# The Mamba stage of a vision tower: decays in PSUM by 512 columns, states written out, the next unit's preparation spread over the states

## The edit

The three blocks of a state are scanned one by one, 512 columns each, and their decays are written by the ACT into two PSUM banks that are used in turn. The product with C of a state follows its own three scans at once, and C has one PSUM bank. B goes through the ring of two general banks. All loops over states are written out. The preparation of unit n+1 is spread over the states of unit n by a fixed table on all engines, as are the projection and the normalisation of the first half over the last unit's states. The step size's last addition and its product with u move from the DVE to the POOL. The Silu of z, which the ACT took from PSUM right at its projection, is now a copy there and a Silu in place later: at state 8 of unit n the ACT does the three Silus of u of unit n+1 and the three of z of unit n. u, dt, dtu and the split rows of B and C are doubled, and the gate has three buffers.

```diff
...
+        u = [sb(f"mam_u{i}", [P, CI, HTOK]) for i in range(2)]
+        gate = [sb(f"mam_gate{i}", [P, CI, HTOK]) for i in range(3)]
...
-        da = [sb(f"mam_da{i}", [P, CI, HTOK]) for i in range(2)]
...
-        b_bank = bank("mam_b_ps")
-        c_bank = [bank(f"mam_c_ps{i}") for i in range(2)]
+        da_bank = [bank(f"mam_da{i}") for i in range(2)]
+        c_bank = bank("mam_c_ps")
...
+        C_AT, PROJ_AT, DT_AT, Z_AT, BURST_AT = {2: 0, 3: 1, 4: 2}, 9, {10: (0, 1), 11: (2,)}, {12: 0, 13: 1, 14: 2}, 8
+        CONV_AT, BC_AT, SOFT_AT, LOG_AT, SUM_AT = {3: 0, 4: 1, 5: 2}, 10, {12: 0, 13: 1, 14: 2}, {13: 0, 14: 1, 15: 2}, {5: 0, 7: 1}
...
 # POOL
+            def step_size(m, c):
+                i = m % 2
+                pool.wait_ge(log_ready, CI * m + c + 1)
+                pool.wait_ge(max_ready, CI * m + c + 1)
+                nc.gpsimd.tensor_tensor(dt[i][:, c, :], dt1[:, c, :], dte[:, c, :], ALU.add).then_inc(dt_ready, 1)
...
+                nc.gpsimd.tensor_tensor(dtu[i][:, c, :], dt[i][:, c, :], u[i][:, c, :], ALU.mult).then_inc(dtu_ready, 1)
+            def drive(s):
+                n = s // NS
+                pool.wait_ge(dtu_ready, CI * (n + 1))
+                pool.wait_ge(b_ready, s + 1)
+                if s >= 2:
+                    pool.wait_ge(scanned, CI * (s - 1))
+                nc.gpsimd.tensor_tensor(dbu[s % 2][:, :, :], dtu[n % 2][:, :, :], b_sb[s % 2][:, :].unsqueeze(1).broadcast_to([P, CI, HTOK]),
+                                        ALU.mult).then_inc(dbu_ready, 1)
...
+            for s in range(N * NS):
+                n, k = s // NS, s % NS
+                drive(s)
+                if n + 1 < N and k in LOG_AT:
+                    step_size(n + 1, LOG_AT[k])
...
 # ACT
+            def decays(s):
+                n, k = s // NS, s % NS
+                for c in range(CI):
+                    q = CI * s + c
+                    if k == 0:
+                        act.wait_ge(dt_ready, CI * n + c + 1)
+                    if q >= 2:
+                        act.wait_ge(scanned, q - 1)
+                    nc.scalar.activation(by_image(da_bank[q % 2][:, :])[:, :, 1:SEQ], by_image(dt[n % 2][:, c, :])[:, :, 1:SEQ], ACT.Exp,
+                                         scale=decay[:, c, k:k + 1]).then_inc(da_ready, 1)
...
+            for s in range(N * NS):
+                n, k = s // NS, s % NS
+                decays(s)
+                if k == BURST_AT:
+                    if n + 1 < N:
+                        silu_u(n + 1)
+                    silu_z(n)
+                    nc.scalar.preload_act_table_set("natural_log_exp_and_others")
+                for use in uses(n, k):
+                    if use[0] == "dt":
+                        softplus_parts(use[1], use[2])
+                    elif use[0] != "out":
+                        evacuate(use)
+                if s + 2 < N * NS:
+                    evacuate(("b", 0, s + 2))
+                if n + 1 < N and k in LOG_AT:
+                    log(n + 1, LOG_AT[k])
...
 # PE
+            def spread_c(s):
+                n = s // NS
+                need(pe, hc_ready, s)
+                nc.tensor.matmul(c_bank[:, :], pick[:, NS + s % NS, :], bc3[n % 2][:, :], start=True, stop=True).then_inc(c_full, 1)
...
+            for s in range(N * NS):
+                spread_c(s)
+                for use in uses(s // NS, s % NS):
+                    prepare(use)
+                if s + 2 < N * NS:
+                    spread_b(s + 2)
+                if s:
+                    add(s - 1)
...
 # DVE
-                scan(0, 0)
-                with dve.Fori(0, NS // 2 - 1) as i:
-                    for j in range(2):
-                        scan(i * 2 + 1 + j, 1 - j)
-                        times_c(i * 2 + j, j)
...
+            def scan(s, c):
+                q = CI * s + c
+                dve.wait_ge(da_ready, q + 1)
+                if c == 0:
+                    dve.wait_ge(dbu_ready, s + 1)
+                    need(dve, hc_ready, s - 1)
+                nc.vector.tensor_tensor_scan(state[s % 2][:, c, :], da_bank[q % 2][:, :], dbu[s % 2][:, c, :], 0.0, ALU.mult, ALU.add).then_inc(scanned, 1)
...
+            for s in range(N * NS):
+                n, k = s // NS, s % NS
+                for c in range(CI):
+                    scan(s, c)
+                times_c(s)
+                if k == 0 and n:
+                    gated_y(n - 1)
+                if n + 1 < N:
+                    if k in CONV_AT:
+                        convolve(n + 1, CONV_AT[k])
+                    if k == BC_AT:
+                        thirds(n + 1)
+                    if k in SOFT_AT:
+                        softplus(n + 1, SOFT_AT[k])
+                else:
+                    if k == 1:
+                        add_out(0, (0, 1))
...
```

More of the change, by code:

```diff
@@ L386, in mamba @@
     units = [(hh, d) for hh in range(2) for d in range(2)]
+    N = len(units)
     with ctx:
@@ new lines, in mamba, with uses @@
+        CONV_AT, BC_AT, SOFT_AT, LOG_AT, SUM_AT = {3: 0, 4: 1, 5: 2}, 10, {12: 0, 13: 1, 14: 2}, {13: 0, 14: 1, 15: 2}, {5: 0, 7: 1}
+        def uses(n, k):
+            m, out = n + 1, []
+            if m < N:
+                if k == 0 and m % 2 == 0:
+                    out += [("xT", m, i) for i in range(2)]
+                if k == 1:
+                    out += [("xd", m, i) for i in range(2)]
+                if k in C_AT:
+                    out += [("c", m, C_AT[k])]
+                if k == PROJ_AT:
+                    out += [("proj", m, 0)]
+                if k in DT_AT:
+                    out += [("dt", m, c) for c in DT_AT[k]]
+                if k in Z_AT:
+                    out += [("z", m, Z_AT[k])]
+            if n == 2 and k in SUM_AT:
+                out += [("sum", 0, SUM_AT[k])]
+            if n == 3 and k in (1, 2):
+                out += [("out", 0, 2 * k - 2), ("out", 0, 2 * k - 1)]
+            return out
@@ L439, in mamba @@
-        setup = sem("mam_setup")
+        w_sem = [sem(f"mam_w_in{i}") for i in range(3)]
+        setup, zeros_set, pick_ready = sem("mam_setup"), sem("mam_zeros_set"), sem("mam_pick_ready")
         decay_ready = sem("mam_decay_ready")
[L441 to L445, removed]
+        conv_ready, u_ready, z_ready = sem("mam_conv_ready"), sem("mam_u_ready"), sem("mam_z_ready")
@@ L465, in _ @@
             nc.gpsimd.memset(xpad[:, :, :, 0:3], 0.0).then_inc(setup, 1)
[L466 to L473, removed]
-                    for j in range(2):
[L476 to L488, removed]
+            pool.wait_ge(setup, 3)
@@ L490, in _ @@
+            for c in range(CI):
+                step_size(0, c)
+            for s in range(N * NS):
[3 more added lines that the diff above has]
+                    step_size(n + 1, LOG_AT[k])
+                if n == 3 and k == 3:
+                    rstd(1)
+                if n == 3 and k == 7:
+                    rstd(2)
+            rstd(3)
+            rstd(4)
         @block.scalar
@@ L492, in _, with evacuate @@
             step = Steps(act, act_steps)
+            def evacuate(use):
+                name, m, i = use
+                ring.wait_full(act, use)
+                src = ring.bank(use)
+                if name == "xT":
+                    ins = nc.scalar.copy(xT[:, i, :], src[0:HD2, :])
+                elif name == "xd":
+                    ins = nc.scalar.activation(xd[:, i, :], src[0:HD2, :], ACT.Identity, bias=b_bm[:, 2 * (m % 2) + i:2 * (m % 2) + i + 1])
+                elif name == "c":
+                    if i == 0 and m:
+                        act.wait_ge(conv_ready, CI * m)
+                    x_t = xpad[:, i, :, 3:PAD] if m % 2 == 0 else xpad[:, i, :, PAD - 1:2:-1]
+                    ins = nc.scalar.copy(x_t, by_image(src[:, :]))
+                elif name == "z":
+                    ins = nc.scalar.copy(gate[m % 3][:, i, :], src[:, :])
+                elif name == "proj":
+                    ins = nc.scalar.copy(bc[:, :], src[0:44, :])
+                elif name == "sum":
+                    ins = nc.scalar.copy(sumT[:, i, :], src[0:HD2, :])
+                elif name == "b":
+                    if i >= 2:
+                        act.wait_ge(dbu_ready, i - 1)
+                    ins = nc.scalar.copy(b_sb[i % 2][:, :], src[:, :])
+                    ins.then_inc(b_ready, 1)
+                    act.wait_ge(b_ready, i + 1)
+                    act.sem_inc(ring.free(use), 1)
+                    return
+                ins.then_inc(ring.free(use), 1)
@@ new lines, in softplus_parts @@
+            def softplus_parts(m, c):
+                use = ("dt", m, c)
+                ring.wait_full(act, use)
+                if m:
+                    act.wait_ge(dt_ready, CI * m)
+                if m >= 2:
+                    act.wait_ge(da_ready, CI * NS * (m - 1))
+                step(nc.scalar.activation(dte[:, c, :], ring.bank(use)[:, :], ACT.Abs, bias=cst[:, c, 5:6]))
```

(225 more changed lines are left out.)

212 lines of the change are left out of this document (67 added, 145 removed).

## The computation

```python
def step(h, inp):                       # _mamba, scanned over the tokens of an image
    dA_t, dBu_t, C_t = inp
    h = dA_t * h + dBu_t
    y = jnp.einsum('bdn,bn->bd', h, C_t)
    return (h, y)
...
u = jax.nn.silu(xconv)                  # 384 channels
dt = jax.nn.softplus(dtx @ dt_w.T + dt_b)
dA = jnp.exp(dt[..., None] * A)         # A: 384 channels x 16 states
dBu = dt[..., None] * Bm[:, :, None, :] * u[..., None]
...
y = ys.transpose(1, 0, 2) + u * Dp
y = y * jax.nn.silu(z)
return y @ out_w.T
...
out_f = _mamba(x_f, *mparams)
out_b = jnp.flip(_mamba(jnp.flip(x_b, axis=1), *mparams), axis=1)
mo = (out_f + out_b) @ bm_out_w.T + bm_out_b
```

## Where the time went without the edit

| what | before |
|---|---|
| median of the runs | 2696.96 us |
| the profiled execution, its own time | 2694.92 us |
| its span in the profile | 2693.1 us |
| mean granted TensorE clock | 0.884 |
| DVE busy, whole span | 1610.2 us (60%) |
| PE busy, whole span | 2146.5 us (80%) |
| first scan starts, last scan starts | 203.9 us, 803.8 us |
| scans (64), busy | 326.2 us, mean 5101 ns, 3325 to 6564 ns |
| products with C (64) | 1720 to 1748 ns each |
| dBu on the POOL (64), busy | 243.1 us, mean 3805 ns |
| decays on the ACT (192), busy | 119.5 us, mean 686 ns |

### One profiled run, no edit

One profiled execution on the slowest core, in us unless ns is written; L12 is line 12 of the kernel. 1 busy time (PEld: TensorE's weight loads), 2 busy tenths in 40 slices (PEclk: granted clock), 3 DMA queues, 4 the chain that ended last, 5 costly groups with the idle time before them and its releaser, 6 DMA issues. The chain is left out here.

```text
span 2693.1 us, 37536 instructions
## 1 busy us (share of the span) xinstructions
PE 2146.5 (80%) x13796; PEld 1340.1 (50%) x13796; DVE 1610.2 (60%) x2657; ACT 860.2 (32%) x1328; POOL 597.0 (22%) x498
## 2 busy tenths in 40 slices
PE   5855746647463899999784999999999999996496
PEld 4721212212121466666753566665666666664385
DVE  3749879598894311111105777777777778775332
ACT  3033242232430311111002545546455455451010
POOL 0005344053442000000001222313323133232101
PEclk9977868878676799999587999999999999998598
DMA  6010000000002277775213011001111011100484
GB/s 166 1 26 0 0 0 0 0 0 0 0 0 74 60 218 220 219 219 167 57 27 73 1 37 37 22 16 36 37 37 36 2 37 37 37 2 1 146 254 142
DMA packets 56946, 164.42 MB, mean 61 GB/s; under 512 B 13430, under 2 KB 30058, under 8 KB 56074
## 3 DMA queue, kind: packets, MB, share of 16 engines
q1 hardware_dynamic: 56042, 160.97, 21.2%
q0 software_dynamic: 768, 1.57, 0.2%
HBM read 153.27 MB, written 9.24 MB: 60 GB/s over the span
## 5 line engine op out<-in xcount | busy, mean ns | idle before, releaser
L629 PE MATMUL mam_y<-s_mam_hc,s_kept_ident 128*128 128x512 f32 x384 | 254.7, 818 | 184.6 <-DVE s_mam_hc L734 184.6
L726 DVE TENSOR_TENSOR_SCAN s_mam_state<-s_mam_da,s_mam_dbu 128x1536 f32<-128x1536 f32 x64 | 326.2, 5101 | 35.8 <-POOL s_mam_dbu L480 30.8
L480 POOL TENSOR_TENSOR s_mam_dbu<-s_mam_dtu,s_mam_b 128x1536 f32<-128x1536 f32 x64 | 243.1, 3805 | 359.0 <-ACT s_mam_b L552 278.3
L1570 PE MATMUL enc_g<-s_enc_h1T,s_enc_w 96*128 96x512 f32 x576 | 260.9, 603 | 15.8 <-ACT s_enc_h1T L1400 15.8
L629 PEld LDWEIGHTS mam_y<-s_mam_hc,s_kept_ident 128*128 128x128 f32 x384 | 93.1, 257 | 320.4 <-DVE s_mam_hc L734 218.8
L1357 POOL TENSOR_TENSOR s_enc_var<-s_enc_var,s_enc_neg_half 128x2 f32<-128x2 f32 x96 | 67.1, 699 | 742.1 <-DVE s_enc_var L1694 742.1
L1580 PE MATMUL enc_g<-s_enc_w,s_enc_gT 128*128 128x192 f32 x1152 | 199.7, 330 | 0.9 <-ACT s_enc_gT L1438 0.9
L1646 DVE TENSOR_SCALAR s_enc_kbd<-s_enc_kT,s_kept_head_rows 96x512 f32<-96x512 f32 x192 | 187.3, 1042 | 18.8 <-ACT s_enc_kT L1408 18.8
L1580 PEld LDWEIGHTS enc_g<-s_enc_w,s_enc_gT 128*128 128x128 f32 x1152 | 185.9, 190 | 5.9 <-issue 1.7
L1506 PE MATMUL enc_g<-s_enc_hT,s_enc_w_qkv 96*96 96x512 f32 x384 | 172.9, 604 | 19.9 <-ACT s_enc_hT L1400 14.1
L1570 PEld LDWEIGHTS enc_g<-s_enc_h1T,s_enc_w 96*128 96x128 f32 x576 | 106.3, 191 | 145.7 <-issue 145.7
(11 more groups left out here) (307 smaller groups left out, 3754.5 us busy)
## 6 DMA issues: line engine op xcount, KB each, us to landing
s_ffn_w<-ffn_w SPq DMA_DIRECT2D x128, 576.0 KB, 3.9
s_enc_w<-enc_w SPq DMA_DIRECT2D x24, 576.0 KB, 8.7
s_moe_wi<-moe_wi SPq DMA_DIRECT2D x23, 576.0 KB, 5.1
s_moe_wo<-moe_wo SPq DMA_DIRECT2D x23, 576.0 KB, 5.2
s_tok_x<-x_grid SPq DMA_DIRECT2D x6, 1296.0 KB, 12.6
s_enc_rows<-enc_rows SPq DMA_DIRECT2D x12, 576.0 KB, 6.8
s_enc_w_qkv<-enc_w_qkv SPq DMA_DIRECT2D x12, 432.0 KB, 3.6
ffn_y_scratch<-s_ffn_y SPq DMA_DIRECT2D x64, 48.0 KB, 3.4
```

The costliest lines, as they stand in the source:

```text
L480: nc.gpsimd.tensor_tensor(dbu[j][:, :, :], dtu[:, :, :], b_sb[j][:, :].unsqueeze(1).broadcast_to([P, CI, HTOK]), ALU.mult).then_inc(dbu_re ...
L629: mm = nc.tensor.matmul(y_bank[c][:, :], kept.ident[:, :], hc[j][:, c, :], start=first, stop=last)
L726: nc.vector.tensor_tensor_scan(state[j][:, :, :].rearrange("p c t -> p (c t)"), da[j][:, :, :].rearrange("p c t -> p (c t)"), dbu[j][:, :, ...
L1570: mm = nc.tensor.matmul(ring.bank(use)[:, :], w_1[f // 2 % 2][:, j, m * P:(m + 1) * P], h1T[:, j, :], start=(j == 0), stop=(j == 1))
```

## On the chip

Faster: a run takes 4.1% less time than it did.

The changed kernel takes 2586.61 us (median of 4 runs, 2580.63 to 2587.98) beside 2696.53 us for the kernel before in the same comparison: 110 us less, a ratio of 0.959 (95% interval 0.9573 to 0.9607). The forecast was 2574 us, within 2540 to 2618.

The account below looks back on a forecast made before the run. The prediction took the DVE to set the stage: states 109 us and hidden boundaries 85 us bound the gain at 194 us; less 25, 16, 18 and 12 us given back, net about 123 us: 2574 us, range 2540 to 2618.

Parts of the forecast that it names:

- The scan's length from two rows: DVE scans: 3.36 us with POOL still, 6.50 beside its full product; PSUM decays escape, three pieces of about 1.15 us.
- The DVE's own work in the preparation: DVE work at the three boundaries that stays: some 20 us each plus 13 for the first half's normalisation, 73 us.
- what the hidden preparation gives back: Estimated losses from spreading preparation over the states: 25, 16, 18 and 12 us, taken off the upper bound.
- preparation's operations standing still beside the POOL: Preparation on the DVE: operations with two SBUF inputs now meet the POOL's products, costing 25 us.
- decays late (ACT): ACT at state 8: six Silus and two table loads hold up the exponentials, 4 us a unit, 16 us.
- dBu late at a new unit (POOL): Into the next unit: late chain of logarithm, step size and first dBu, 6 us three times, 18 us.
- PE: PE and semaphore hitches, costing 12 us.
- the 194 us that the forecast had as an upper bound: Whole kernel: most that could be gained, 109 us from the states plus 85 us from the boundaries.
- the 109 for the states: 64 states at 5.3 us each on the DVE: 339 us instead of 448.
- the 85 for the boundaries: Three boundaries between units cost about 158 us; 73 us of DVE work stays, so up to 85 are hidden.
- The way to slower: Two PSUM banks prevent exponential and scan overlapping: a state 8.2 us, 2735 us in all; slower by over 0.2%: chance 0.04.

## Afterwards

### Why the prediction was right

**The main cause.** The kernel before lost about 1.7 us per state to scans that stood still while the POOL made dBu, and the change takes the scan out of that by reading the decays from PSUM. Shown three ways: with the decays back in SBUF, and nothing else changed, the kernel took 2661 us (ratio 0.988 to the kernel before) instead of 2587 (0.959), and its scans were busy 302 us instead of 221; with the POOL's product cut to a third the kernel before took 2577 us, its median scan 3.36 us instead of 5.05; and in the trace of the changed kernel no scan of 512 columns takes over 1.224 us, whatever the POOL does.

**The scan's length from two rows.** The forecast read a scan of 3.36 us with the POOL idle and one of 6.50 beside a whole POOL product as a standstill, and took from the undisturbed product with C (1.72 us, one input in PSUM) that a scan with decays in PSUM would escape. That held; three pieces take 3 x 1.20 us, not 3 x 1.15, and a state takes 5.17 us instead of the forecast 5.3. States: 331 us instead of 339.

The Trainium skill, page "SBUF — State Buffer", section "Who interferes with whom", says the same in general: a DVE instruction with two SBUF inputs contends with a GpSimd instruction that reads SBUF, and one with at most one SBUF input doesn't contend outside the two-port modes; by the summary of the page the second to issue waits until the first is done. This case's traces agree: with the decays in SBUF a scan of 512 columns took 2.98 us, of which 1.90 lay beside the POOL's product; with them in PSUM the first scan of a steady state lay wholly beside it, and none of the 192 took over 1.224 us. And where the scan had come first, a POOL product of 1.28 us took up to 4.34.

**The DVE's own work in the preparation.** Forecast 73 us, from two windows across boundaries. The changed kernel has 172 us outside its states; less 56.6 of standstill beside the POOL, 36.7 of idle time ahead of scans (46.5 less the 9.8 ahead of the first one) and 2.4 of waits for the PE, that leaves 77, small gaps among them.

**The step that was mis-sized: what the hidden preparation gives back.** The forecast took 71 us off the gain for waits and standstills that spreading the preparation would bring; about 95 us came. Term by term:

| term | forecast | measured |
|---|---|---|
| preparation's operations standing still beside the POOL | 25 us | 56.6 us |
| decays late (ACT) | 16 us | 23.7 us, 8 times |
| dBu late at a new unit (POOL) | 18 us | 12.7 us (22.5 less 9.8 at the start) |
| PE | 12 us | 2.4 us |

The standstill is the sum, from the first scan to the last product with C, of what each operation took above its undisturbed length: first convolution operation 16.5 us, first softplus correction 16.5, softplus's addition of one 5.5, maximum 3.1, the three parts of B and C 9.5, gating 2.0, normalisation 3.5. The forecast counted operations that read two tensors from SBUF, and for these 25 us was about right: they stood still for 27 us. What it had at nothing is the operations that read one SBUF tensor beside constants or per-partition values (the convolution's first operation, the addition of one, the casts to bf16, a subtraction of the normalisation): they stood still for 30 us. And where a softplus piece comes, the POOL runs step size and dBu in one go, so that the DVE stood still for all of a dBu: 3.80 us for an operation of 0.69. The ACT's waits came only by half from the burst of Silus and table loads (3.9 us a unit, three times). The rest came where the ACT, in order, waits for the PE before it makes the next decays: 3.8 us behind the input projection in the first unit, 1.8 us in the second, 4.8 us behind the first half's output projection in the third.

So of the 194 us that the forecast had as an upper bound, the 109 for the states came in fuller than forecast (117), while the 85 for the boundaries were given back whole, and more: with the preparation put back between the units the kernel takes 2566 us, ratio 0.9536 instead of 0.959. The forecast's net for the boundaries, 85 hidden less 71 given back, was a gain of 14 us; measured was a loss of 14 (172 us outside the states instead of 158). Part of the good hit is luck: 24 us more given back and 4 more of own work were partly made up by 8 us less on the states and 5 us gained outside the stretch, which left the span 15 us and the median 13 us above the forecast.

**The way to slower** (exponential and scan in series on two banks) didn't come: in the steady state the ACT wrote one bank while the DVE scanned from the other (an exponential at 257.40 us, within three scans that took 3.45 us from 256.14), and the DVE waited for the ACT 8 times in 192 scans.

### What to carry to other kernels

Read the shortest and the longest instance of an operation, not its mean: 3.3 and 6.5 us for the same scan told of a neighbour that stops it. Moving one input to PSUM was worth 0.029 to 0.041 of the ratio, by how the preparation lay, of a whole gain of 0.041; spreading the preparation was worth between 0.006 and -0.005. When DVE and POOL work side by side, work that is moved from a quiet boundary into that stretch isn't hidden: count for the first operation of each piece the rest of the POOL's operation beside it, and see whether the boundary was dearer. Here the time outside the states was 151 us with the preparation in one block and 172 us with it in pieces.

### What the runs showed of the hardware that was not expected

A scan costs the same per column from PSUM as from SBUF: median 1197 to 1199 ns for 512 columns with the decays in PSUM, 1193 to 1197 with them in SBUF, and 3359 ns for 1536 columns; three pieces, one behind the other, end after 3.45 us, 0.09 us more than the one.

Single-input operations on fp32 stood still as well: a cast of 32x512 took 3.54 us beside the POOL, 0.42 without; an addition of a constant to 128x512 took 1.48 instead of 0.43. The product with C, with one input in PSUM, never did: 1753 to 1755 ns in all 64 instances of the changed kernel, with the POOL's product beside it in the steady state. The same section of the Trainium skill names casts and operations with a scalar as able to take the shared pair in a two-port mode; the traces here agree that they stand still, and none shows the mode they ran in.
